# Pieces of the mixing spread over the steps of a scan, four factor sums on VectorE, and four weighted sums on TensorE through diagonal factors

### Which function is being tuned?

```python
x  = L0_attn_x                                  # (8, 512, 128)
xn = layernorm(x)
s  = attn(xn)       # a scan over 512 steps: state = layernorm(state @ A_bar + b_t), y = c_t * state
                    # then (ys @ D_w.T + D_b) * sigmoid(gate)
f  = ffn(xn)        # xn + abel * (1 - g) + moe * g, moe = two of eight experts per row,
                    # g = sigmoid(concat(abel, moe) @ gc_w + gc_b), one number per row
out = x + s * silu(f)
```

### Which lines change?

1. The mixing is scheduled by turns counted from round 0. `vector_mixing(dve, at)` is called in `vector_step` *ahead* of the wait for psY: two rows in each of six steps out of eight, then `mix_activated` and `mix_gate`. `first_turn(n)` is 98 + 8n for tiles 0 to 3 and 142 + 8(n - 4) for tiles 4 to 7. `secant_part` moves ahead of that wait too.
2. The gate's argument is made on DVE by three small instructions for all four columns at once (`dot_piece`), and ACT only takes one tanh (`gain_tanh`): 1 activation instead of 8. `values` is written one activation to a step (`value_piece`).
3. LATE_SUMS = 4: tiles 4 and 5 too are summed on PE, in steps 20 to 23 and 28 to 31 of round 4, in place of `keep_warm` there. Their diagonals are written two to a step. In the tail the sum of tile 6 stands ahead of the products 4, that of tile 7 ahead of the products 6.
4. The matmul psK stands behind `tensor_step` (and in bank 1), `C_proj` of tiles 6 and 7 behind the first two steps of round 4, and the copy to `start_now` ahead of the other copies at a boundary. `keep_warm` of round 4 uses bank 7.
5. SP writes x of tiles 0 to 5 to the output behind its last fetch, and POOL adds the result by six accumulating DMAs (`pool_tail`) in place of seven sums on POOL and their stores. DVE makes the sums of tiles 6 and 7.

The diff, cut to its core:

```diff
-        psN, psN2, psK = banks[0][:, S:2 * S], banks[0][:, 2 * S:3 * S], banks[0][:, 5 * S:6 * S]
+        psN, psN2, psK = banks[0][:, S:2 * S], banks[0][:, 2 * S:3 * S], banks[1][:, 0:S]
...
+                vector_mixing(dve, r * L)
...
             root(dve, r, k, prev)
-            if r == ROUNDS - 1:
-                late_work(dve, k)
+            vector_mixing(dve, r * L + k)
+            secant_part(dve, r, k)
             dve.wait_ge(sem("root"), r * L + k)
             dve.wait_ge(sem("product"), turn)
             dve.scalar_tensor_tensor(out=state(r, k), in0=psY, scalar=Rho[:, k:k + 1], in1=Dv[:, k, :],
                                      op0=ALU.mult, op1=ALU.add).then_inc(sem("state"), 1)
+            if r == 3 and k == 1:
+                dve.wait_ge(sem("kept"), 1)
+                dve.tensor_copy(secant_y, psK).then_inc(sem("kept"), 1)
...
+                dve.tensor_copy(start_now, psN).then_inc(sem("state"), 1)
                 dve.tensor_copy(kept_old if r == 0 else secant_y, psN2)
...
+                dve.wait_ge(sem("secant"), 7 * (r - 2) + 6)
+                dve.scalar_tensor_tensor(out=start_now, in0=secant_y, scalar=x_factor, in1=psN, op0=ALU.mult, op1=ALU.add).then_inc(sem("state"), 1)
                 if r == 2:
                     dve.tensor_copy(new_old, psN)
...
-        ACT_MIX = {93: 0, 101: 1, 109: 2, 117: 3}
-        DVE_MIX = {97: 0, 105: 1, 113: 2, 121: 3}
-        FIRST_LATE = 8
-        LATE_SUMS = 6
+        PAIRS = (0, 1, 4, 5, 6, 7)
+
+        def first_turn(n):
+            return (98 if n < NB // HALVES else 4 * L + 14) + 8 * (n % (NB // HALVES))
+
+        LATE_SUMS = 4
+        ADDED = 6
         UNPACED = 5
-        GATHERS = 80
-        LATE_GATHERS = 4 * L - 4
+        GATHERS = 82
+        LATE_GATHERS = 4 * L - 2
...
         def mix_gains(dve, n):
-            dve.wait_ge(sem("dot_part"), 2 * n + 2)
+            dve.wait_ge(sem("gain_tanh"), n + 1)
...
+        def dot_piece(dve, n, piece):
+            part = slice(n * SUB, (n + 1) * SUB)
+            u, dots = gains[:, n % 4, 0], gains[:, n % 4, 2:4]
+            if piece == 0:
+                dve.wait_ge(sem(f"pulled{n % 3}"), 32 * SUB * (n // 3 + 1))
+                dve.tensor_tensor(dots, pulls[:, n % 3, :, :, P], top[:, 5:7, part], ALU.mult).then_inc(sem("dot_part"), 1)
+            elif piece == 1:
+                dve.wait_ge(sem("dot_part"), 3 * n + 1)
+                dve.tensor_tensor(u, dots[:, 0], dots[:, 1], ALU.add).then_inc(sem("dot_part"), 1)
+            else:
+                dve.wait_ge(sem("dot_part"), 3 * n + 2)
+                dve.tensor_tensor(u, u, dot_h[:, part], ALU.add).then_inc(sem("dot_part"), 1)
...
+        def diagonal_pieces(act, n, first, end):
+            for i in range(first, end):
+                part, s = divmod(i, SUB)
+                if i == 0:
+                    act.wait_ge(sem("mix_gains"), n + 1)
+                    if n >= LATE_SUMS + 2:
+                        act.wait_ge(sem("ffn"), n - 1)
+                t = act.activation(diagonal(n, part, s), ident[:, :], ACT.Copy, scale=gains[:, n % 4, 2 + part, s:s + 1])
+                if i == 3 * SUB - 1:
+                    t.then_inc(sem("diagonals"), 1)
+
+        def weighted_sum(pe, n, s):
+            if s == 0:
+                pe.wait_ge(sem("diagonals"), n - LATE_SUMS + 1)
+                if n in (LATE_SUMS + 1, LATE_SUMS + 2):
+                    pe.wait_ge(sem("activated"), n)
+            pe.matmul(mix_bank(n)[:, s, :], ident[:, :], values[n % 3][:, s, :], start=True, stop=False)
             for part in range(3):
-                for s in range(SUB):
-                    t = act.activation(diagonal(n, part, s), ident[:, :], ACT.Copy, scale=gains[:, n % 4, 2 + part, s:s + 1])
-            t.then_inc(sem("diagonals"), 1)
-
-        def weighted_sum(pe, n):
-            pe.wait_ge(sem("diagonals"), n - LATE_SUMS + 1)
-            for s in range(SUB):
...
-            t.then_inc(sem("ffn"), 1)
...
+        def vector_mixing(dve, at):
+            for n in range(NB):
+                o = at - first_turn(n)
+                if -6 <= o < -3:
+                    dot_piece(dve, n, o + 6)
+                elif o == -1:
+                    mix_gains(dve, n)
+                elif o in PAIRS and n < LATE_SUMS:
+                    i = 2 * PAIRS.index(o)
+                    mix_piece(dve, n, i)
+                    mix_piece(dve, n, i + 1)
+                elif o in (10, 11) and n < LATE_SUMS:
+                    mix_piece(dve, n, o + 2)
+                elif o in (12, 13) and n == LATE_SUMS:
+                    mix_piece(dve, n, o)
+            if at == 4 * L + 17:
+                scaled_by_C(dve, 0, 0)
+            elif at == 4 * L + 30:
+                scaled_by_C(dve, 0, 1)
+
+        def value_piece(act, n, s):
+            q = n * SUB + s
+            if s == 0 and n >= 3:
+                act.wait_ge(sem("mixed"), n - 2)
+            act.activation(values[n % 3][:, s, :], X[:, q, :], ACT.Identity, scale=r1[:, q:q + 1], bias=nm1[:, q:q + 1])
+
+        def gain_tanh(act, n):
+            act.wait_ge(sem("dot_part"), 3 * n + 3)
+            act.activation(gains[:, n % 4, 1], gains[:, n % 4, 0], ACT.Tanh).then_inc(sem("gain_tanh"), 1)
+
+        def silu_tanh(act, n):
+            act.wait_ge(sem("ffn"), n + 1)
+            if n >= 2:
+                act.wait_ge(sem("activated"), n - 1)
+            act.activation(silus[n % 2], values[n % 3] if n < LATE_SUMS else mix_bank(n), ACT.Tanh, scale=0.5).then_inc(sem("silu_tanh"), 1)
+
+        def scalar_mixing(act, at):
+            for n in range(NB):
+                o = at - first_turn(n)
+                first = -10 if n == NB - 1 else -7
+                if first <= o < first + SUB:
+                    value_piece(act, n, o - first)
+                elif o == -3:
+                    gain_tanh(act, n)
+                elif o == (7 if n < LATE_SUMS else 10):
+                    silu_tanh(act, n)
 
         outb = experts[:, :, :].rearrange("p e w -> p (e w)")[:, 0:NB * T].rearrange("p (b s h) -> p b s h", b=NB, s=SUB)
...
-            if n == NB - 1:
+            if n >= ADDED:
                 dve.wait_ge(sem("gated_ssm"), NB * again + n + 1)
...
+                if n == 4:
+                    for s in range(SUB):
+                        weighted_sum(pe, 6, s)
+                elif n == 6:
+                    pe.wait_ge(sem("state_affine"), 3)
+                    for s in range(SUB):
+                        weighted_sum(pe, 7, s)
                 ssm_products(pe, 0, n)
...
+        def residual_rows(sp, again):
+            if again:
+                sp.wait_ge(sem("rows_added"), 16 * ADDED)
+                sp.wait_ge(sem("out_stored"), 16 * (NB - ADDED))
+            for n in range(ADDED):
+                sp.dma_start(out_rows[:, n * SUB:(n + 1) * SUB, :], X[:, n * SUB:(n + 1) * SUB, :]).then_inc(sem("residual"), 16)
+
         def pool_tail(pool, again):
-            for n in range(NB - 1):
+            pool.wait_ge(sem("residual"), 16 * ADDED * (again + 1))
+            for n in range(ADDED):
                 pool.wait_ge(sem("gated_ssm"), NB * again + n + 1)
-                pool.tensor_tensor(outb[:, n], outb[:, n], X[:, n * SUB:(n + 1) * SUB, :], ALU.add).then_inc(sem("summed_rows"), 1)
+                pool.dma_start(out_rows[:, n * SUB:(n + 1) * SUB, :], outb[:, n], accum_op=ALU.add).then_inc(sem("rows_added"), 16)
...
                         for i in range(BODY_STEPS):
+                            tensor_step(pe, turn + (PER + i + 1))
                             if i == 0:
-                                pe.wait_ge(sem("state_T"), turn + (PER + 1))
...
                 for k in range(L):
                     tensor_step(pe, 4 * PER + k + 1)
+                    if k in (0, 1):
+                        C_proj(k + 5, k + 6)
                     if k == 11:
                         pe.wait_ge(sem("rows_copied_out"), BODY + TILES)
                     if k in (11, 19, 27):
                         state_transposes(pe, 0, k // 8 - 1)
-                        keep_warm(pe, 1, 2)
+                        keep_warm(pe, 1)
+                    elif k in (20, 21, 22, 23, 28, 29, 30, 31):
+                        weighted_sum(pe, 4 if k < 24 else 5, k % 4)
                     elif k in (25, 26):
                         if k == 25:
                             pe.wait_ge(sem("CT_copied"), NB)
                         ssm_products(pe, 0, k - 25)
                     else:
-                        keep_warm(pe, 3, 2)
+                        keep_warm(pe, 3)
                 tensor_boundary(pe, 5 * PER)
-                keep_warm(pe, 2, 2)
...
+                    if k in (2, 3):
+                        C_rows(k + 3, k + 4)
+                    elif k in (14, 22, 29):
+                        state_affine(act, 0, (k - 14) // 7)
+                    if 14 <= k < 20:
+                        diagonal_pieces(act, 4, 2 * (k - 14), 2 * (k - 14) + 2)
```

(47 more changed lines are left out.)

126 lines of the change are left out of this document (18 added, 108 removed).

### What did one profiled run look like?

How to read it: one execution, slowest core, us unless ns; L and a number is a source line. 1 busy time by engine, 2 the same in 40 slices (tenths; PEclk the granted TensorE clock), 3 DMA queues, 4 the chain that set the end, 5 groups by cost and what they waited for, 6 DMA issues and landing times.

```text
span 412.4 us, 12028 instructions
## 1 busy us (share of the span) xinstructions
PE 341.7 (83%) x4252; PEld 250.8 (61%) x4283; DVE 287.5 (70%) x1356; ACT 209.0 (51%) x601; POOL 147.6 (36%) x187
## 2 busy tenths in 40 slices
PE   1846979998999999899999997778677887888893
PEld 0735966675666567778588775456546643345583
DVE  2888356986777778788776764767486865686863
ACT  1214892503434346567376567285639544546750
POOL 6060000136665645563000373343300037664251
PEclk9975995969999999999999998898889999899787
DMA  8359300004011307858648598157603422221031
GB/s 267 86 174 338 98 1 0 2 15 162 38 45 45 121 38 258 289 200 281 210 155 293 163 294 264 38 179 231 197 25 140 165 54 52 51 50 41 8 149 55
DMA packets 52678, 54.33 MB, mean 132 GB/s; under 512 B 6648, under 2 KB 38559, under 8 KB 52639
## 3 DMA queue, kind: packets, MB, share of 16 engines
q1 hardware_dynamic: 37695, 38.21, 27.4%
q0 software_dynamic: 4096, 8.43, 7.5%
q10 hardware_dynamic: 10848, 7.25, 5.8%
HBM read 14.11 MB, written 16.56 MB: 74 GB/s over the span
## 4 chain that ended last, share of the span: by engine, by line
PE 45%; DVE 22%; issue 15%; ACT 8%; DMA 6%; POOL 2%; SPq 1%; ACTq 0%; DVEq 0%; POOLq 0%
PE bank L1082 9%; PE bank L364 5%; DMA record<-experts 4%; PE bank L1459 4%; PE bank L1468 3%; DVE ring L986 2%; DVE wT L974 2%; PE bank L1365 2%; PE bank L1432 2%; PE bank L1425 2%; PE bank L1441 2%; PE bank L397 2%; DVE xpad L1223 2%; POOL pulls L1703 2%; PE bank L423 1%
## 5 line engine op out<-in xcount | busy, mean ns | idle before, releaser
L1703 POOL DMA_INDIRECT pulls<-expert_rows,slots x64 | 60.6, 947 | 126.0 <-PE bank L1082 77.5
L1082 PEld LDWEIGHTS bank<-Mrep,wT 32*32 32x32 f32 x2560 | 45.2, 106 | 68.4 <-issue 66.6
L1082 PE MATMUL bank<-Mrep,wT 32*32 32x64 f32 x2560 | 70.4, 223 | 19.2 <-DVE wT L974 16.3
L1689 POOL DMA_INDIRECT sorted_rows<-late,slots x64 | 61.7, 964 | 49.2 <-PE bank L1082 40.4
L1562 ACT ACTIVATE desk<-bank,record 128x128 f32<-128x128 f32 x156 | 48.6, 362 | 44.3 <-PE bank L1459 43.4
L986 DVE SCALAR_TENSOR_TENSOR ring<-bank,Rho,Dv 128x64 f32<-128x64 f32 x124 | 35.2, 284 | 37.6 <-PE bank L1082 33.4
L1468 PE MATMUL bank<-record,desk 128*128 128x129 f32 x312 | 50.3, 285 | 10.0 <-ACT desk L1562 10.0
L1459 PE MATMUL bank<-desk,record 128*128 128x128 f32 x312 | 56.0, 302 | 2.9 <-DMA record<-experts 2.9
L1468 PEld LDWEIGHTS bank<-record,desk 128*128 128x128 f32 x312 | 42.2, 197 | 12.0 <-issue 11.6
L1459 PEld LDWEIGHTS bank<-desk,record 128*128 128x128 f32 x312 | 41.1, 191 | 10.5 <-ACT desk L1556 2.5
L364 PE MATMUL bank<-bias,ones 128*128 128x512 bf16 x134 | 42.5, 411 | 3.6 <-issue 3.2
(11 more groups left out here) (327 smaller groups left out, 639.3 us busy)
## 6 DMA issues: line engine op xcount, KB each, us to landing
record<-experts SPq DMA_DIRECT2D x78, 290.5 KB, 3.1
sorted_rows<-zero_rows SPq DMA_DIRECT2D x2, 2496.0 KB, 17.5
expert_rows<-rows_out ACTq DMA_DIRECT2D x12, 322.5 KB, 4.6
desk<-sorted_rows SPq DMA_DIRECT2D x12, 320.0 KB, 3.5
X<-in_L_attn_x ACTq DMA_DIRECT2D x4, 512.0 KB, 6.7
out<-experts SPq DMA_DIRECT2D x8, 256.0 KB, 2.1
expert_rows<-rows_out ACTq DMA_DIRECT2D x6, 193.5 KB, 2.9
desk<-sorted_rows SPq DMA_DIRECT2D x6, 192.0 KB
```

The costliest lines, as they stand in the source:

```text
L1082: t = pe.matmul(psY[q], wT[q, 32 * c:32 * c + 32], Mrep[q, c, :], start=(c == 0), stop=(c == 1))
L1689: pool.indirect_dma_start(sorted_rows[h], bass.IndirectOffsetOnAxis(ap=slots[:, j, q:q + 1], axis=0), z_rows[:, q, :], None)\
L1703: pool.indirect_dma_start(pulls[:, n % 3, j, s, :], None, expert_rows[n // (NB // HALVES)], bass.IndirectOffsetOnAxis(ap=slots[:, j, q:q + ...
```

### How long did it take before?

| | us |
|---|---|
| median of 3 runs | 410.07 |
| lowest and highest run | 407.74, 411.96 |
| the profiled execution's own time | 414.33 |
| span of the profile | 412.4 |
| mean granted clock of PE | 0.92 of full |

### What was predicted before the run?

PE bounds round 1; in round 3 PE and DVE take turns, and ACT's blocks hold back gelus. Terms -3.7 - 15.2 - 1.0 - 0.7 + 0.4 = -20.2 us, from the 410.07 median to 390 us; range 382 to 400.

### What happened to the run time?

The kernel now needs 5.5% less time.

| | before | after |
|---|---|---|
| median of 10 runs each, side by side, us | 413.29 | 388.59 |
| lowest and highest run, us | 407.74, 418.45 | 385.89, 393.34 |
| profiled execution, us | 414.33 | 387.85 |
| its span, us | 412.4 | 386.0 |
| mean granted clock of PE | 0.92 | 0.95 |

The ratio of the times is 0.9454 (95% interval 0.9404 to 0.9505), so 5.5% faster; forecast were 390 us. The three runs shown before had a median of 410.07, the ten of this comparison 413.29.

A forecast was written before the change was run, and what follows sets the result against it.

The forecast's parts named there:

- Round 2's end: Boundary of round 2: splitting ACT's blocks removes about 2.7 of 3.19 us wait and 1 us of low clock, -3.7 us.
- Round 3: Mixes of tiles 0 to 3 spread over DVE's steps: 75.2 to 60.0 us, -15.2; bounds 57.7 with nothing late, and 66.
- the allowance of 2.3 us for late records and late gelus: Round 3: 2.3 us added to the 57.7 summed from below, for late records and ACT's extra 0.4 us in a step.
- psK and the copies: Step 0 and three boundaries: psK no longer ahead, start_now copied first; both together -1.0 us, bounds 0 and -1.5.
- Round 4: C_proj moved, gather waits, extra mix pieces, sums on PE and late diagonals together -0.7 us, bounds -3.5 and +3.
- Step 8: Round 4: the state waits 0.3 us for tile 4's gather in place of 2.17: -1.6, and 0.9 of low clock.
- the two waits for late diagonals: Round 4, steps 20 and 28: PE waits for diagonals ACT writes in the same step, some 0.5 us twice: +1.0.
- The tail: PE stays the chain and keeps its low-clock stretch; 0.3 us saved at the start, DVE's end +0.5: +0.4, bounds -3 and +5.
- The low clock goes with the waits: Rival, chance 0.12: the lower clock level also leaves round 4's boundary, tail 3 us less, round 3 at lower bound: 384 us.
- ACT late in round 3: Rival, chance 0.20: ACT's 24 pieces of 0.3 us lengthen steps, round 3 takes 66 to 67 us, kernel 396 us.
- The x rows collide: Rival, chance 0.08: SP's six x DMAs delay tile 4's gathers by 4 us, so step 8 waits 4 us more: 394 us.
- The accumulating DMAs: Rival, chance 0.06: each holds POOL's queue 7.3 us or more, so they end the kernel: 410 us or slower.

The follow-up runs named there:

- the run with ACT's blocks: Changed kernel, but ACT writes a tile's values in one block and the gate's argument and tanh in another, at the old turns; ratio 0.9855 to the kernel before.
- The last kernels: Changed kernel with five edits to round 4, tail and output, tiles 0 to 6 or only 0 to 3 by accumulating DMAs; ratios 0.9414 and 0.9265 to the kernel before.
- the kernel with late rows: Changed kernel with tiles 4 and 5 summed on DVE, C_proj replacing idle matmuls, tail reordered, tile 6 accumulated too; ratio 0.9414 to the kernel before.
- the control: The changed kernel unedited, run beside the edits; ratio 0.9450 to the kernel before, span 385.9 us.

### Why the prediction came out right, and where it was off

**Round 2's end (-3.7, measured -4.6): right.** The wait fell to 0.55 us and the low clock behind it went entirely; the round lies 1.4 us below round 1.

**Round 3 (-15.2, measured -19.0): right mechanism, mis-sized.** It ended below the lower bound of 57.7. The term that was mis-sized most is the allowance of 2.3 us for late records and late gelus, which had nothing to pay for. The rest of the 3.8 us is spread: the first two steps take 2.8 instead of 3.0, tile 0's eight 13.3 instead of 13.9, and everything behind them 0.8 us less than worked out, as a pair fits into PE's pitch (1.62 and not 1.66 us). The single steps were near what was worked out: 1.70 with a wide piece, 1.77 or 1.78 with dots beside it (one of 1.96), 1.84 to 1.88 with gains. Summing a stage from below worked; adding for lateness, when the change takes away the causes of lateness, did not.

**What the 19 us were.** The prediction began with the earlier trace rows, bunches of rows on DVE. Undone by themselves these give back 5.7 us. ACT's blocks give back 8.2 in round 3 and 19.2 over the kernel. That leaves 5.1 of the 19.0, if the parts add up, which no run tested: none undoes all of them at once. One candidate is the silu's tanh. Before, that of a tile stood right behind the gate's block of the next tile, and DVE waited for it once per tile: 1.74 us for tile 0, and for tiles 1 and 2, by the timeline of DVE in the kernel before,

```profile
296.37 0.69 DVE L1228 SCALAR_TENSOR_TENSOR xpad<-xpad 128x512 f32<-128x512 f32 x1 [1.40 <-ACT xpad L1305]
316.11 0.69 DVE L1228 SCALAR_TENSOR_TENSOR xpad<-xpad 128x512 f32<-128x512 f32 x1 [1.73 <-ACT xpad L1305]
```

together 4.9. Every experiment kept the new place of that tanh, so this third part is argued from the rows and not shown by a run. Another candidate is the clock: a mean of 0.92 over the 75.2 us before is 12 us at the lower level, so up to 6 us of the gain, and the run with ACT's blocks brought back only half of that time (0.95 over 64.3 us). The stretches of rounds 2 and 3 before lie at waits of PE for gelus, of 1.9 to 2.4 us, so this candidate too leads back to ACT. What the runs show is that ACT's blocks weigh more in round 3 than DVE's bunches, 8.2 against 5.7; how the remaining 5.1 divide stays open. The prediction, which worked round 3 out from its new instructions, didn't need the split, but it put the bunches of DVE first.

**psK and the copies (-1.0): not borne out.** Rounds 0 and 1, which the rest of the change doesn't touch, became 0.6 us shorter. Of these 0.1 are in round 0, which takes 52.0 us in nearly every trace of the changed order; the other 0.5 are in round 1, and its 54.8 us before lie within the 54.1 to 54.9 that it takes in most of the edited kernels. The boundaries of rounds 2 and 3 hide their share. No run undid this edit.

**Round 4 (-0.7, measured -1.1): right in sum, off in several terms.** `C_proj` was to save 0.5. Before, the first step took 2.97 us with it ahead; after, steps 0, 1 and 2 take 1.20, 2.13 and 2.06 against 2.97, 1.35 and 1.27: 5.39 against 5.59, since the idle matmuls of steps 0 and 1 were kept beside it. The last kernels show what it took to save: with `C_proj` in their place the three take 4.12. Step 8 gave 1.9 (3.18 to 1.27), where 1.6 were forecast, steps 9 and 10 another 0.9 as the low clock went, as forecast, and the gather wait was 0.25 for 0.3. The steps with sums take 1.44 to 1.49, more than the 0.05 us each that were forecast above a free step of 1.26. Of the two waits for late diagonals, 0.5 us each, one came, in step 28:

```profile
353.35 0.49 PE L1289 MATMUL bank<-xpad,ident 128*128 128x128 f32 x2 [0.68 <-ACT record L1280]
```

In step 20 PE doesn't wait for a diagonal: that step takes 2.02 us, but so it does in the kernel with late rows, which has no sum there. A pause of PE of 0.97 us in step 14 has no place in the forecast.

**The tail (+0.4, measured -0.9): wrong in one term.** The low clock at the boundary was to stay. PE's idle did stay (1.33 us in one piece, where it was 0.86 and 0.55), but the stretch became shorter. The windows around it, before and then after:

```profile
387.00:395.00 8.00, 7.56 (x28) 5.54 (x28) 7.93 (x16) 6.29 (x21) 2.95 (x2) 0.57 0.17 66
```

```profile
361.00:366.00 5.00, 4.23 (x17) 3.23 (x18) 4.93 (x13) 4.42 (x15) 1.80 (x2) 0.66 0.09 7
```

With two levels, a mean of 0.57 over 8 us is 6.9 us at the lower one, and 0.66 over 5 us is 3.4. Two products fall into it (1.91 and 1.61 us) instead of three. At the lower level PE does half, so 3.5 us less of it are 1.7 us of work, which is more than the 1.3 us between forecast and measurement. Nor does that idle decide by itself that the stretch comes. In the runs with rows behind the state, with four rows to a step and with the values in one block, the tail's instructions and the idle of 1.33 us are the same, yet no such stretch follows, and the tail takes 27.7 us in place of 29.2. Its window in the last of them, up to the last product:

```profile
358.60:383.00 24.40, 19.41 (x159) 16.30 (x157) 15.35 (x41) 10.31 (x32) 5.40 (x6) 1.00 0.51 81
```

What decides it stays open, and a difference of spans below 2 us can be this alone. The rest was as said: six instructions of DVE at the end, 0.69 us each.

**The rivals.** *The low clock goes with the waits* was half true, and of the rivals it has the largest part in the miss, 1.3 us in the tail and some of the 0.9 in round 2: over rounds 2 to 4 the clock is 1.00, in the tail half the stretch is left. It also says where much of the gain lies: means of 0.95, 0.92 and 0.97 over 57.5, 75.2 and 49.4 us are 21 us at the lower level before, and none after, so up to 10 of the 24.7 us that rounds 2 to 4 gained, an estimate. The rule of the Trainium skill cited for it ("TensorE: Matmul & The Clock Gate", HAM oscillation: a fall where the engine waits for data between groups of matmuls) fits the rounds, where the stretches went with the waits and came back with them in the run with ACT's blocks; that the tail keeps its stretch whole, as the prediction drew from it, does not. *ACT late in round 3* was wrong: twenty-four single pieces between gelus cost nothing that is seen. *The x rows collide* was wrong: they landed more slowly than the 2.1 us of a store in the tail, in 2.6 to 4.8 us, but step 8 waits only 0.25 us for the gather, and round 3 is as long without them. *The accumulating DMAs* don't end the kernel; with one near the end the plain store behind it lands late, and the kernel without such a one is 1.6% faster.

### What carries over to other kernels?

Work on a side engine can cost by where its unbroken blocks stand, not by its sum: 4 us for each tile in two blocks one step apart cost 19 us of the kernel, in blocks four steps apart about 5, and the same work in single pieces, with its smallest part on another engine, nothing that is seen. A part of such a price is the lower clock level that came with the waits. When a wait names an engine, follow it until you reach the one that was busy with something else. For a stage that a change rids of its causes of lateness, sum the instructions from below and leave the allowance out; and keep accumulating DMAs away from the end, with plain stores last. Before a difference of one or two us in a single trace is explained, look at stages that the edit doesn't touch.

### What did the hardware show beyond the forecast?

**PE pauses with nothing to wait for.** In round 4 of eight of the eleven edited kernels, of the control and of the changed kernel there is a gap of 0.77 to 1.92 us among the matmuls of a step, put down to "issue"; in the kernel before none is over 0.6. In all ten traces one packet of the instruction queue q8 starts 0.4 to 2.0 us before the gap does: at 329 us with the gap to 331.52 in the changed kernel, at 324 with the one to 326.42 with rows behind the state, at 321 with the one to 323.89 with late rows. The window of the DMA queues for 321 to 322 us of the last:

```profile
q0 software_dynamic: 22, 0.02, 10.2%
q8 instruction: 1, 0.02, 5.8%
```

It fits that PE waits for its own program while POOL's gathers fill the queues, but that isn't shown: of the six such packets in round 4 of the changed kernel one has a gap behind it, the kernel before has such packets and no gap, and no run tested it. Where a stage's length is compared by one or two us, such a step is to be looked for first.

**Landing times near each other.** An accumulating DMA of 256 KB took 4.1 to 7.0 us to land in the changed kernel (median 5.3), against 2.1 for most plain stores, and issuing it held POOL 0.86 us or somewhat more. A plain store sent 1.4 us behind one took 5.0. But the last store can be slow without one near it: the eighth of the kernel before took 3.7.

**The end of the span.** From DVE's last instruction to the end of the span there are 3.9 us in the changed kernel, 4.4 with four plain stores, 6.2 with POOL sums and eight plain stores, and 8.4 with seven accumulating DMAs. The output path doesn't explain it by itself: the kernel before has the path of the third and 4.1 us. The landing of the last store takes 2.5, 3.9, 2.9 and 5.0 of them. What fills the rest, 1.5, 0.5, 3.3 and 3.3 us, stays open.
